# Unit order 0 1 2, h scaled by 16 in its normalization, and its low part made on GpSimd

### What does this kernel compute?

```python
h = jnp.maximum(_layernorm(x), 0.0)
for l in range(3):                      # x below is this h, per graph of 64 nodes
    scores = leaky(x @ attn_w[l, :d] + (x @ attn_w[l, d:]) + attn_b[l])   # all pairs
    attn = softmax(where(mask, scores, -inf))
    h = layernorm(x + attn @ x) * g1[l] + beta1[l]
    ff = gelu(h @ W1[l] + b1[l]) @ W2[l] + b2[l]
    x = layernorm(h + ff) * g2[l] + beta2[l]
# then: residual, layernorm, relu, one linear map, and a sum of label biases
```

### Which lines change?

The order of the units is changed, so that layers come as 0 1 2 in the steady part and a group's next layer follows four slots later where it was five for most. The variance of h's layer norm is scaled by 16 to the power of -2, so h comes out 16 times as large; its high part is a plain copy. The low part, one VectorE operation over four tiles, becomes four GpSimd subtractions of one tile each, placed ahead of hb. The row c1 and the epsilon of the y norm carry the factor 16 too.

```diff
-ORDER = "000011012120120210210210" "210210210210201021112222"
+ORDER = "000011102120212012012012" "012012012012002011112222"
...
                     turn(ht[w.j % 2][:, 0, :, :, :], h_hi, ht_in)
-                    sp.wait_ge(h_lo_ready, w.done(1, 1))
+                    sp.wait_ge(h_lo_ready, w.done(R, R))
...
                 if w.there():
-                    pool.wait_ge(h_ready, w.done(R, R))
+                    wait(pool, ht_in, w.done(32))
+                    pool.wait_ge(h_hi_ready, w.done(1, 1))
+                    for r in range(R):
+                        nc.gpsimd.tensor_tensor(h_lo[:, r, :], h[:, r, :], h_hi[:, r, :], ALU.subtract).then_inc(h_lo_ready, 1)
                     wait(pool, y_ready, upto(v, 2))
...
                     pool.wait_ge(hg_ready, w.done(R, R))
+                    if j == -1:
+                        pool.wait_ge(rows_scaled, 1)
...
-                        wait(act, h_lo_ready, w.done(1))
+                        wait(act, h_lo_ready, w.done(R))
...
-                        nc.scalar.activation(h_hi[:, :, :], h[:, :, :], ACT.Copy, scale=SA).then_inc(h_hi_ready, 1)
+                        nc.scalar.activation(h_hi[:, :, :], h[:, :, :], ACT.Copy).then_inc(h_hi_ready, 1)
...
-                            nc.vector.scalar_tensor_tensor(out=y[:, 2 * i:2 * i + 2, :], in0=ps_f[i][:, :, :], scalar=1.0 / (SA * SW),
+                            nc.vector.scalar_tensor_tensor(out=y[:, 2 * i:2 * i + 2, :], in0=ps_f[i][:, :, :], scalar=1.0 / SW,
...
-                    if c == 5 and w.there():
-
-                        wait(dve, ht_in, w.done(32))
-                        dve.wait_ge(h_hi_ready, w.done(1, 1))
-                        nc.vector.scalar_tensor_tensor(out=h_lo[:, :, :], in0=h[:, :, :], scalar=SA, in1=h_hi[:, :, :],
-                                                       op0=ALU.mult, op1=ALU.subtract).then_inc(h_lo_ready, 1)
...
-                        aggregate(LN_Y, y_mv, v.done(R, R), y_var)
+                        aggregate(LN_Y, y_mv, v.done(R, R), y_var, eps=EPS * SA ** 2)
...
-                        aggregate(LN_U, u_mv, w.done(R, R), u_var, eps=EPS * SA ** 2)
+                        aggregate(LN_U, u_mv, w.done(R, R), u_var, eps=EPS * SA ** 2, scale=SA ** -2)
...
-                        dve.wait_ge(rows_in, 16 * 5)
+                        dve.wait_ge(c1_ready, 1)
+                        nc.vector.tensor_scalar(c1_r[:, :, :], c1_r[:, :, :], SA, None, ALU.mult).then_inc(rows_scaled, 1)
```

More of the change, by code:

```diff
@@ L534, in body @@
                 if j < TURN and j == 1:
-                    pool.wait_ge(rows_scaled, 2)
+                    pool.wait_ge(rows_scaled, 3)
                 if v.there():
```

### What did one profiled run look like?

One profiled execution on the slowest core, in us unless ns is written; L12 is line 12 of the kernel. 1 busy time (PEld: TensorE's weight loads), 2 busy tenths in 40 slices (PEclk: granted clock), 3 DMA queues, 4 the chain that ended last, 5 costly groups with the idle time before them and its releaser, 6 DMA issues.

```text
span 1423.0 us, 25037 instructions
## 1 busy us (share of the span) xinstructions
PE 1305.8 (92%) x8496; PEld 888.9 (62%) x8496; DVE 1172.1 (82%) x3352; ACT 991.5 (70%) x1613; POOL 885.5 (62%) x1157
## 2 busy tenths in 40 slices
PE   5899999998999899989899998999989899899894
PEld 4566666665666566756576575666756576576562
DVE  5789888889888987898978879798897978978662
ACT  3577877867767776677868677686677767767642
POOL 2455765766676666656756676576667647756751
PEclk9999999999999999999999999999999999999997
DMA  7121111222221322113221131312222112112222
GB/s 266 20 74 20 31 46 31 50 53 56 45 64 38 68 52 52 46 31 75 42 67 20 37 79 31 68 36 62 53 35 67 31 30 53 31 30 47 58 74 75
DMA packets 177487, 76.25 MB, mean 54 GB/s; under 512 B 145968, under 2 KB 173648, under 8 KB 177360
## 3 DMA queue, kind: packets, MB, share of 16 engines
q1 hardware_dynamic: 177360, 74.66, 23.0%
HBM read 32.69 MB, written 8.39 MB: 29 GB/s over the span
## 4 chain that ended last, share of the span: by engine, by line
PE 41%; DVE 23%; ACT 15%; POOL 10%; issue 8%; DMA 3%; SPq 0%; ACTq 0%; DVEq 0%; POOLq 0%
PE ps_f L927 15%; PE ps_h L914 14%; DVE dots_junk L745 5%; DVE act_lo L861 4%; ACT ps_h L597 3%; DVE stage L810 3%; PE ps_a L970 3%; PE ps_a L992 3%; ACT y L634 2%; POOL rstd L485 2%; DVE stats L718 2%; PE ps_a L1007 2%; POOL hb L526 2%; DVE stats L759 2%; DMA stage<-in_x 2%
## 5 line engine op out<-in xcount | busy, mean ns | idle before, releaser
L914 PE MATMUL ps_h<-ht,w_hi 128*128 128x512 f16 x1536 | 460.5, 382 | 44.6 <-DVE act_lo L861 39.2
L597 ACT ACTIVATE ps_h<-ps_h,b_f 128x512 f32<-128x512 f32 x384 | 253.1, 659 | 296.1 <-PE ps_h L914 295.2
L927 PE MATMUL ps_f<-w_hi,act_hi 128*128 128x256 f16 x1536 | 419.7, 273 | 12.3 <-DVE y L767 12.3
L927 PE MATMUL ps_f<-w_lo,act_hi 128*128 128x256 f16 x1536 | 419.3, 273 | 0.0
L927 PE MATMUL ps_f<-w_hi,act_lo 128*128 128x256 f16 x1536 | 419.3, 273 | 0.0
L861 DVE SCALAR_TENSOR_TENSOR act_lo<-ps_h,act_hi 128x512 f16<-128x512 f32 x384 | 262.1, 685 | 86.9 <-ACT act_hi L601 82.7
L914 PE MATMUL ps_h<-ht,w_lo 128*128 128x512 f16 x768 | 293.2, 382 | 0.0
L526 POOL TENSOR_TENSOR hb<-h,g_r 128x256 f32<-128x256 f32 x192 | 156.3, 845 | 194.1 <-ACT h L615 194.1
L485 POOL TENSOR_TENSOR rstd<-var,half 128x4 f32<-128x4 f32 x128 | 172.3, 1346 | 146.8 <-DVE neg_mean L728 146.8
L914 PEld LDWEIGHTS ps_h<-ht,w_hi 128*128 128x128 f16 x1536 | 145.9, 98 | 158.0 <-DVE act_lo L861 51.5
L601 ACT ACTIVATE act_hi<-ps_h 128x512 f16<-128x512 f32 x384 | 229.3, 597 | 12.2
(11 more groups left out here) (99 smaller groups left out, 1959.9 us busy)
## 6 DMA issues: line engine op xcount, KB each, us to landing
x_in<-in_x SPq DMA_DIRECT2D x16, 512.0 KB, 4.2
stage<-in_x SPq DMA_DIRECT2D x16, 512.0 KB, 4.5
out<-stage SPq DMA_DIRECT2D x32, 256.0 KB, 2.2
stage<-in_w SPq DMA_DIRECT2D x6, 1024.0 KB, 9.0
adjt_in<-in_adj_t SPq DMA_DIRECT2D x32, 128.0 KB, 4.3
adj_in<-in_adj SPq DMA_DIRECT2D x16, 128.0 KB, 2.6
attn_r<-in_attn_w SPq DMA_DIRECT2D x1, 768.0 KB, 5.3
ht<-h_hi SPq DMA_TRANSPOSE x48, 3.2
```

The costliest lines, as they stand in the source:

```text
L597: nc.scalar.activation(held[:, :], held[:, :], ACT.Gelu, bias=b1_f[:, now.p, c:c + 1], scale=1.0 / (SA * SW)).then_inc(act_ready, 1)
L914: mm = nc.tensor.matmul(ps_h[(v.j * C + c) % HELD][:, :], a[:, v.p, k, c * P:(c + 1) * P], ht[v.j % 2][:, b, :, k, :], start=(k == 0 and n ...
L927: mm = nc.tensor.matmul(ps_f[r // 2][:, r % 2, :], a[:, c % RING, r * P:(r + 1) * P], b[:, v.p, c, :], start=(c == 0 and r % 2 == 0 and n ...
```

### How long did it take before?

| | |
|---|---|
| median of 3 runs | 1423.81 us (1423.7 to 1426.17) |
| the profiled execution, its own time | 1424.76 us |
| its span | 1423.0 us |
| TensorE matmul busy | 1305.8 us (92%) |
| VectorE busy | 1172.1 us (82%) |
| ScalarE busy | 991.5 us (70%) |
| GpSimd busy | 885.5 us (62%) |
| mean granted TensorE clock | 0.985 |

### What happened to the run time?

Change in run time: +6.6%.

The changed kernel takes 1517.93 us (median of 4 runs, 1517.45 to 1518.31) against 1424.28 us before: a ratio of 1.0656, 95% interval 1.0641 to 1.0671. It is 93.7 us slower. The profiled execution has a span of 1515.7 us at a mean granted TensorE clock of 0.985, the same as before, so the clock plays no part.

A forecast was written before the change was run, and what follows sets the result against it. TensorE, busy 92% of the span, was taken as the bound; a possible gain near 35 us would mostly buy waiting, while GpSimd's longer path cost about 15 x 2 = 30 us, less a few, giving 1443 us, range 1393 to 1490.

The forecast's parts named there:

- 15 x 2 = 30 us less a few: Whole kernel: about 15 groups of three slots each lose about 2 us net, the likeliest outcome; slower given 0.55.
- TensorE waited mostly for VectorE's act_lo: TensorE: busy 92% of the span, its waits said to be mostly for act_lo from VectorE.
- near-loop: GpSimd's in-order path from xs to xs: 28.9 us in the slot shown, forecast about 31 us there.
- four subtractions of about 3.2 us: GpSimd ahead of hb: four added h_lo subtractions, each like its 0.73 to 0.85 us operations, about 3.2 us per unit.
- the wait of about 2 us: GpSimd ahead of hb: it can start only after h_hi, about 2 us after h.
- the light slots: GpSimd in slots with 4.5 and 2.5 us of idle time: these were to just absorb the addition.
- 2 us per three slots: Steady slots: each three lose 2 to 3 us from GpSimd's longer path, about 15 times.
- the 3 us of entry work: The long GpSimd slot that was timed: moved entry work takes about 3 us off, against 5.3 us added.
- ScalarE standing at xn: ScalarE: it would hold at xn for rstd, with the gelus behind it; no separate size given.
- closes the loop: Order 0 1 2: the next layer comes four slots behind instead of five, so dots wait for the newest xs.
- the relief of VectorE would mostly buy waiting: VectorE: the 2.5 us taken from it in each of about 15 one-hot slots mostly buys waiting.
- The gain on VectorE: VectorE: loses h_lo, 1.21 us in each of 48 units; with moved off-mask work, near 35 us could come off.

### Why the direction was right and the size wrong

**What was forecast.** Slower, 1443 us, in a range of 1393 to 1490. Measured: 1517.93 us, outside the range; the loss is 94 us where 19 were forecast. The sum that was given, 15 x 2 = 30 us less a few, would have led nearer to 1450 us. And where it said that TensorE waited mostly for VectorE's act_lo, that was 39.2 of the 117 us in which TensorE was idle, the largest single wait but a third of them.

**The cause.** In every slot GpSimd, VectorE and ScalarE form one closed path: the dots on xs, u's statistics, u's rstd, h, h_hi (the high part of h), then hb (h times a row), y's rstd, hb again, xs, and from there the next dots. Before the change it seldom held the end back: of the chain of waits GpSimd had 10%, TensorE 41%. The change put two things into it ahead of hb: the wait for h_hi in place of h (in one slot 841.4 instead of 839.3 us, 2.1 us) and four subtractions that make the low part of h (2.5 us). The mean slot became 29.50 us instead of 27.57, which over 47 slots is 90 of the 94 us. The runs show it from several sides. The new order of units alone takes 1410.3 us. The new order with only the wait for h_hi put ahead of hb takes 1462.1 us, 52 us more. The wait and the subtractions together, which is the change, take 1517.9 us, 108 us more. Leaving three of the four subtractions out of the change gives 1442.0 us, 76 us back. Moving all four behind y's rstd, with hb waiting for h again and the same work, gives 1447.7 us, 70 us back.

**The path itself was read rightly.** The prediction named this near-loop, timed it in one slot at 28.9 us, and forecast about 31 us there; three slots in a row after the change measure 30.3, 29.9 (the one of its kind) and 28.4 us from xs to xs. The terms were near too: four subtractions of about 3.2 us measured 2.6 us a unit (126.1 us over 48), the wait of about 2 us measured 2.1 us.

**The step that failed** is that the light slots, the two in three that are not the long one it timed, "with 4.5 and 2.5 us of idle GpSimd time, just absorb the addition". They did not. From one start of h_hi to the next, three slots of the repeating part take 28.0, 26.7 and 28.0 us with the new order alone; with the whole change the same three take 30.2, 29.7 and 28.9 us. All grew, and the shortest grew most. (Before, under the old order, three such slots took 30.0, 28.0 and 26.8 us.) The opening shows it more plainly: its third to ninth slot took 25.4 to 25.9 us before and 28.4 to 29.4 us after. That is 24 us of loss in seven slots, for which the forecast of 2 us per three slots has some 5. In quarters:

| starts of h_hi, units | before | after | growth |
|---|---|---|---|
| 0 to 12 | 311.5 us | 342.4 us | 30.9 us |
| 12 to 24 | 342.1 us | 364.9 us | 22.8 us |
| 24 to 36 | 340.8 us | 354.8 us | 14.0 us |
| 36 to 47 (11 slots) | 301.5 us | 324.3 us | 22.8 us |

In the repeating part (24 to 36) that is 3.5 us per three slots where 2 to 3 were forecast, so there the forecast was not far off; most of the loss lies elsewhere. Idle time had been taken for slack. After the change GpSimd still stands 2.47, 2.61 and 5.42 us in one slot, and in the longest of these ScalarE runs nine operations back to back from the moment GpSimd's shift is there. Such waits are work of others inside the same path and do not shrink to make room. The real slack of a slot was what TensorE's own work left above one full turn of the path. It was not nothing: of the 4.6 us put in, the mean slot grew by 2.25 us against the new order alone (27.25 us). The prediction also took the 3 us of entry work moved out of one slot as a relief, though the work only moved to another slot of the same path, the one of 30.3 us.

**ScalarE standing at xn**, the normalization of y, was forecast and is there: its wait for y's shift rose from 12.2 to 115.8 us. It is one link of the path and not the whole cause. With y's rstd made ahead of the wait for h_hi the standing fell to 12.8 us, and the time only to 1487.1 us: 31 us back, a third of the loss.

**The order.** The prediction held that the order 0 1 2, by putting the next layer four slots behind, closes the loop, as the dots then wait for the newest xs. Such waits rose (32.7 us in all, against 10.9 us with the old order put back), but the loop needs no such order: with the old order and all the rest as changed the kernel is as slow (1514.7 us; the intervals overlap). The chain then turns mostly over ScalarE: it stands at xn until y's shift is there, the gelus stand behind it, and VectorE's dots and u's statistics behind those. It takes that turn 23 times with the old order and 14 times with the new one. No run took away both, so what the old order would give with y's rstd made early is open. The order alone is a gain, 1410.3 us, 0.9% less than before. The forecast that the relief of VectorE would mostly buy waiting once h_lo stands on GpSimd fits what was measured.

**The gain on VectorE**, 1.21 us of h_lo a unit, brought nothing that can be seen: VectorE's busy time fell from 1172.1 to 1135.9 us, and its wait for act_hi rose from 82.7 to 192.9 us. What remains open is how much it would give by itself; no run took the whole of h_lo from VectorE without putting some of it somewhere else. Also unresolved is how the 52 us of the run with the wait divide between the wait itself and the VectorE operations that ran longer in it.

### What carries over to other kernels?

Before work is put into the idle time of an engine, ask of each idle stretch whether the engine that ends it had been waiting for this one: if it had, the stretch is part of a closed path and is no slack by itself, however low the busy share. To price such a path, add up one full turn of it, waits included, for every kind of slot, the shortest too, and compare it with the slot of the bottleneck engine. The difference is the slack (here about 2.3 of the 4.6 us put in); what goes beyond it counts in nearly every slot (four fifths of three subtractions did). Taking one link out of such a path gives back only what the next way round leaves, as the old order and the early rstd show. A dependent side product, such as a low part, belongs behind whatever the others wait for, but early enough for its own reader: behind y's rstd it cost 37 us over the order alone instead of 108, and meanwhile TensorE's waits for its transpose rose to 45.7 us, from 5.0 us with the order alone.

### What did the runs show of the hardware?

VectorE's h_lo, which has two SBUF inputs, and GpSimd's hb, which reads SBUF, slow one another. In the run where both were released by the same event, h_lo took 1.78 us (median of 48) instead of 1.21, and the four hb operations in one slot 4.00 us instead of 2.78, of which the second alone took 1.71 us. The Trainium skill, "SBUF — State Buffer", section "SBUF: two separate sides", says that whichever of the two starts first holds the pair of ports which they share for its whole instruction, and the other fully blocks. The trace agrees to within some 0.15 us: the four hb operations are longer by 1.22 us, one h_lo of 1.21 us, and h_lo is longer by 0.57 us, where the hb tile of 0.72 us that had started 0.02 us before it had 0.70 us left.

The kernel before paid the same price elsewhere: its y-side rstd on GpSimd took 2.04 us beside VectorE's h_lo, where an undisturbed one takes 1.0 us:

```profile
729.25 2.04 POOL L485 TENSOR_TENSOR rstd<-var,half 128x4 f32<-128x4 f32 x1
```

```profile
729.22 1.21 DVE L793 SCALAR_TENSOR_TENSOR h_lo<-h,h_hi 128x1024 f16<-128x1024 f32 x1
```

The group of rstd operations, kernel before:

```profile
L485 POOL TENSOR_TENSOR rstd<-var,half 128x4 f32<-128x4 f32 x128 | 172.3, 1346 | 146.8 <-DVE neg_mean L728 146.8
```

And after:

```profile
L485 POOL TENSOR_TENSOR rstd<-var,half 128x4 f32<-128x4 f32 x128 | 134.6, 1052 | 119.8 <-DVE neg_mean L733 119.8
```

So although the subtractions add 126.1 us to GpSimd, its busy time rose by only 66.6 us (885.5 to 952.1), and 37.7 of the 59.5 us between come from this group. By the slot shown, a part of what looked like GpSimd's own work was time blocked by VectorE. A subtraction that writes float16 took a median of 0.67 us, a little less than the 0.73 us of its float32 products.
